# Attention block on one core: a quarter of the block moves issued by GpSimd instead of ScalarE

## The chip, the core and the metric

The kernel runs on one core of a Trainium2 chip. The engines are TensorE (PE, with PEld for its weight loads), VectorE (DVE), ScalarE (ACT), GpSimd (POOL) and SyncE (SP); SP, ACT and POOL can issue DMAs, which run on the core's 16 DMA engines. The metric is the device time of one execution in microseconds.

## What is computed

512 latents attend to 6250 inputs in 8 heads of 64, followed by an output projection, a layer norm, a feed-forward part and a second layer norm:

```python
q = (M @ Wq.T).reshape(e, h, dh).transpose(1, 0, 2)          # e = 512, h = 8, dh = 64
k, v = jnp.split(x @ Wkv.T + bkv, 2, axis=-1)                # n = 6250 inputs of width 256
sim = jnp.where(mask, jnp.einsum('hid,hjd->hij', q, k) * dh ** (-0.5), -1e9)
attn = jax.nn.softmax(sim, axis=-1)
out = jnp.einsum('hij,hjd->hid', attn, v).transpose(1, 0, 2).reshape(e, h * dh) @ Wo.T + bo
m = layer_norm(out + M)
z = layer_norm(jax.nn.relu(m @ W1.T + b1) @ W2.T + b2 + m)
```

All of it is float32. The kernel splits the operands of most products into a high and a low part (names ending in _hi and _lo) and adds three products.

## The kernel before

The inputs are taken in 7 chunks of 896. A chunk is worked on in four pairs of heads, p = 0 to 3, and a pair in four rounds, t = 0 to 3, each a tile of 128 latents; n counts the pairs over all chunks, 28 in all. Every engine walks the same list of steps, `chunk_schedule`, and picks its own kinds, so the list sets each engine's order. The lists are written by hand: `ROUNDS` has one string for each pair and round (`FIRST` for two pairs of the first chunk). Each engine runs its instructions in order, and semaphores tie the engines together. The steps of a pair:

- S: PE makes the scores of a tile for both heads (L890), DVE adds the mask and takes the running minimum into negmax (L734). PE's S of round 0 waits for klo_done, the keys of that pair.
- E: ACT takes the exp (L579). X: DVE transposes 32 x 32 blocks of prob into st (L745), one round later.
- Moves: a 32 x 32 transposition is completed by 16 DMAs that carry blocks from 32 partitions to other 32 (st to pt, 112 KB each). There are two such moves per pair, i = 0 for the tiles of rounds 0 and 1, i = 1 for those of rounds 2 and 3. SP issues 12 of the 16 (kind M, L387), ACT four (kind B, L631). All 16 count on one semaphore, landed[buf]. M0 stands in round 2 and B0 in round 3 of the pair itself; M1 stands in round 0 and B1 in round 1 of the next pair.
- W: PE multiplies pt by the values two pairs later (L944), after waiting for landed. X waits for landed as well, before it writes a half of st again, two and a half rounds after the move was let go.
- Z (round 1, for the pair before): POOL makes drop (L461), ACT alpha (L635), and POOL then updates total twice and acc once (L467 to L472).
- K, H, L (round 1, for the pair after): PE makes the keys, ACT copies them to k_raw (L602), POOL splits them into k_hi and k_lo (L486, L489). J0 and J1 (pair 2): POOL splits the next chunk of x (L499, L501), after SP has loaded it (R, L395). V and C are the values (ACT's copy L588) and outT (ACT's copy L610).
- In pair 3 POOL prepares the next chunk's mask, one tile a round (L442).

So POOL's order in round 1 is: updates of total and acc, in pair 2 J0, then k_hi and k_lo.

Of the kernel before, what the change touches and what calls it, by code (L numbers as in the profile page):

```python
# [15 lines left out]
D = 256  # L16
# [5 lines left out]
QT = E // P  # L22
PAIRS = HEADS // 2
# [16 lines left out]
KEYS_RING = 1  # L40
QUAD = 4
LANES = P // QUAD
PAIR_LANDED = 16 * QUAD * QUAD

# [4 lines left out]

ROUNDS = (
    ('S E0 E1 W0 W1 W2 W3 X M1 R0',
     'S E0 V1 E1 Z K H L X B1',
     'S E0 E1 F W4 W5 W6 C A X M0 Q',
     'S E0 E1 V2 X B0'),
    ('S E0 E1 W0 W1 W2 W3 X M1',
     'S E0 V3 E1 Z K H L X B1',
     'S E0 E1 F W4 W5 W6 C A X M0',
     'S E0 E1 V4 X B0'),  # L60
    ('S E0 V5 E1 W0 W1 X M1',
     'S E0 V6 E1 Z K H J0 L X B1',
     'S E0 E1 F W2 W3 W4 A X R1 M0',
     'S E0 E1 W5 W6 C X B0 J1 I'),
    ('S E0 E1 W0 W1 W2 W3 X M1',
     'S E0 E1 Z F K H L A X B1',
     'S E0 E1 W4 W5 W6 C X M0',
     'S E0 E1 N0 X B0 O'),
)


# [1 line left out]

FIRST = (
    ('S U2 E0 E1 X M1 R0',
     'S E0 E1 Z K H L X B1',
     'S U3 E0 E1 U4 X M0 Q',
     'S U5 E0 E1 U6 X B0'),
    ('S U7 V0 E0 V1 E1 X M1',
     'S E0 E1 Z K H L X B1',  # L80
     'S V2 E0 V3 E1 X M0',
     'S E0 V4 E1 X B0'),
)


def chunk_schedule(first, last):

    out = []
    for p in range(PAIRS):
        for t in range(QT):  # L90
            for word in (FIRST if first and p < len(FIRST) else ROUNDS)[p][t].split():
                kind, i = word[0], int(word[1:] or 0)
                step = (kind, p, i)
                if kind == "S":
                    step = (kind, p, t)
                elif kind == "E":
                    step = (kind, p, (t, i))
                elif kind == "X":
                    step = (kind, p, t - 1) if t else (kind, p - 1, QT - 1)
                elif kind == "V":  # L100
                    step = (kind, 0, i)
                elif kind == "N":
                    if last:
                        continue
                    step = ("V", 1, i)
                elif kind == "U":
                    step = (kind, 0, i)
                elif kind in "WC":
                    step = (kind, p - 2, i)
                elif kind in "FA":  # L110
                    step = (kind, p - 3, i)
                elif kind in "KHL":
                    step = (kind, p + 1, i)
                elif kind in "MB":
                    step = (kind, p - i, i)
                elif kind == "Z":
                    step = (kind, p - 1, i)
# [5 lines left out]
    if last:  # L123
        a, b = PAIRS - 2, PAIRS - 1
        out.extend([("F", 1, 0), ("A", 1, 0), ("N", 1, 0)])
        out.extend([("X", b, 3), ("M", b, 1), ("B", b, 1), ("Z", b, 0), ("I", b, 1), ("O", b, 1)])
        out.extend([("G", 0, 0), ("T", 0, 0), ("D", 0, 0)])
        out.extend([*(("W", a, kt) for kt in range(3)), ("G", 1, 0), ("T", 1, 0), ("D", 1, 0)])
        out.extend([*(("W", a, kt) for kt in range(3, KT)), ("C", a, 0), ("Y", 0, 0), ("F", a, 0), ("A", a, 0), ("N", a, 0)])
        out.extend([("Y", 0, 1), ("Y", 0, 2), ("Y", 0, 3), ("G", a, 0), ("T", a, 0), ("D", a, 0)])  # L130
        out.extend([*(("W", b, kt) for kt in range(KT)), ("C", b, 0), ("Y", 1, 0), ("F", b, 0), ("A", b, 0), ("N", b, 0)])
        out.extend([("Y", 1, 1), ("Y", 1, 2), ("Y", 1, 3), ("G", b, 0), ("T", b, 0), ("D", b, 0)])
        out.extend([("Y", 2, t) for t in range(QT)])
    return out

# [1 line left out]
def build(nc, x, mask, mt, mn, wq, wk, wv, bk, bv, wo, bo, w1, b1, w2, b2, out):  # L137
    with ExitStack() as ctx:
# [99 lines left out]
        exp_done = sem("exp_done")  # L238
        xposed = sem("xposed")
        landed = [sem(f"landed{b}") for b in range(4)]  # L240
        v_filled, v_copied = sem("v_filled"), sem("v_copied")
        f_filled, acc_added = sem("f_filled"), sem("acc_added")
        pv_done = sem("pv_done")
# [187 lines left out]
        def _(pool):  # L431
# [20 lines left out]
            def body(c, sched, parity):  # L452
# [4 lines left out]
                for kind, p, i in sched:  # L457
                    if kind == "Z":
# [11 lines left out]
                        if is_past(n, PAIRS):  # L470
                            pool.wait_ge(acc_added, n - PAIRS + 1)
                        nc.gpsimd.tensor_tensor(by_head(acc[:, own]), by_head(acc[:, own]), per_head(alpha, own), ALU.mult).then_inc(acc_scaled, 1)  # L472
                    if kind == "U" and i % 2 == 1:
                        own = i // 2
                        pool.wait_ge(q_copied, own)
# [68 lines left out]
        def _(act):  # L544
# [26 lines left out]
            def body(c, sched, parity):  # L571
                for kind, p, i in sched:
# [39 lines left out]
                    if kind == "T":  # L612
                        act.wait_ge(aoT_filled, p + 1)
                        nc.scalar.activation(ao2[0][:, p], gather_bank(p), ACT.Identity, bias=bv_sb[:, p:p + 1]).then_inc(aohi, 1)
                    if kind == "B":
                        buf = move_buf(p, i)
                        read = in_register(act, KT * (n - 1)) if is_past(n, 2) else None
                        written = in_register(act, 2 * (QT * n + 2 * i + 2))
                        act.wait_ge(zeroed, 2)
                        if isinstance(n, int) and n == 0:  # L620
                            act.wait_ge(wv_lo, 1)
                            act.wait_ge(wk_lo, 2)
                        if isinstance(n, int) and n < 2:
                            act.wait_ge(q_filled, PAIRS if n else 1)
                        if read is not None:
                            act.wait_ge(pv_done, read)
                        act.wait_ge(xposed, written)
                        for turn in (3,):
                            for a in (0, 2, 1, 3):
                                b = (a + turn) % QUAD  # L630
                                act.dma_start(pt[LANES * b:LANES * b + LANES, buf, a],  # L631
                                              st[LANES * a:LANES * a + LANES, i, b]).then_inc(landed[buf], 16)
                    if kind == "Z":
                        act.wait_ge(drop_ready, n + 1)
                        nc.scalar.activation(alpha[:, p % PAIRS], drop[:, p % PAIRS], ACT.Exp).then_inc(alpha_ready, 1)  # L635
# [47 lines left out]
        def _(dve):  # L683
# [28 lines left out]
            def body(c, sched, parity):  # L712
                final = isinstance(c, int) and c == CHUNKS - 1
                for kind, p, i in sched:
# [24 lines left out]
                    if kind == "X":  # L739
                        g, t2 = i // 2, i % 2  # L740
                        if t2 == 0 and is_past(n, 1):
                            dve.wait_ge(landed[move_buf(p - 1, g)], PAIR_LANDED * moves(c, p - 1))
                        for h in range(2):
                            dve.wait_ge(exp_done, U * n + 2 * i + h + 1)
                            nc.vector.transpose(  # L745
                                st[:, g].rearrange("p b (h k) (t i) -> p h k b t i", h=2, t=2)[:, h, :, :, t2],
                                prob[:, i % 2, h].rearrange("p (k b i) -> p k b i", b=QUAD, i=LANES)).then_inc(xposed, 1)
# [5 lines left out]
                    if kind == "N":  # L753
# [2 lines left out]
                        dve.wait_ge(acc_added, n + 1)  # L756
                        dve.wait_ge(inv_ready, p + 1)
                        nc.vector.tensor_tensor(by_head(acc[:, p]), by_head(acc[:, p]), per_head(inv, p), ALU.mult).then_inc(norm_ready, 1)
                    if kind == "D":
                        dve.wait_ge(aohi, p + 1)  # L760
                        nc.vector.scalar_tensor_tensor(out=ao2[1][:, p], in0=gather_bank(p), scalar=bv_sb[:, p:p + 1], in1=ao2[0][:, p],
                                                       op0=ALU.add, op1=ALU.subtract).then_inc(aolo, 1)
# [50 lines left out]
        def _(pe):  # L813
# [58 lines left out]
            def body(c, sched, parity):  # L872
                banks = bank_plan(c, sched)
                for step in sched:
# [56 lines left out]
                    if kind == "W":  # L931
                        if i == 0:
# [3 lines left out]
                                pe.wait_ge(v_copied, 4)  # L936
                            for g in range(2):
                                pe.wait_ge(landed[move_buf(p, g)], PAIR_LANDED * moves(c, p))
                        if p == 0:
                            pe.wait_ge(v_copied, KT * c + i + 1)  # L940
                        first_buf = move_buf(p, 0)
# [145 lines left out]
```

## Time and profile before

| what | value |
|---|---|
| three runs | 675.67, 677.04, 677.51 us (median 677.04) |
| span of the profiled execution, first to last instruction | 675.9 us |
| PE busy | 628.5 us, 93% |
| DVE busy | 548.6 us, 81% |
| ACT busy | 363.6 us, 54% |
| POOL busy | 255.3 us, 38% |
| block moves | 672 issued by SP, 224 by ACT, 112 KB each |

The profile is of one execution. "Busy" leaves out DMA issues, waits and register work, so ACT's and SP's time for issuing is not in these shares. The attention stage ends at about 545 us, the feed-forward part and the norms follow. In the rows below, "idle before" is time in which an engine had nothing running, with what released it.

### The profile page before, as it was taken

Reading aid. Unit: us, or ns where it says so; the run is one execution under the profiler, and the core shown is the slowest. Engines: PE = TensorE matmul, PEld = TensorE weight load, DVE = VectorE, ACT = ScalarE, POOL = GpSimd, SP = SyncE. Lnnn points to the kernel's source line nnn. Section 1 sums busy time; section 2 is a strip of 40 time slices with the busy share of each in tenths; the row PEclk is TensorE's granted clock in tenths of the full one; section 3 lists DMA queues with packets and bytes.
Section 4 is the critical chain, followed back from the end, with each engine's and each line's share of the span. In section 5 each row is a group of like instructions: output and inputs, shape, how many; then the busy total and the mean of one; then the engine's idle time right before and its main releaser. Section 6 shows DMA issues by size and latency. Waiting matters only on the chain.

```text
span 675.9 us, 10712 instructions
## 1 busy us (share of the span) xinstructions
PE 628.5 (93%) x3382; PEld 393.6 (58%) x3382; DVE 548.6 (81%) x797; ACT 363.6 (54%) x659; POOL 255.3 (38%) x312
## 2 busy tenths in 40 slices
PE   4999999999999999999999999999998786999996
PEld 3775565545565565655555566555654344688884
DVE  4889999999999999899999999899998826333334
ACT  5576566566665566556665565556564313333332
POOL 3662632264224632164226522363212405422224
PEclk9899999999999999999999999999999798899999
DMA  8079889888898899888997999888787981033221
GB/s 286 11 204 224 219 206 257 215 202 219 232 224 202 214 216 244 209 204 210 238 237 182 221 228 232 207 217 213 197 201 182 264 243 67 32 97 99 90 87 62
DMA packets 56099, 128.30 MB, mean 190 GB/s; under 512 B 15856, under 2 KB 20976, under 8 KB 55792
## 3 DMA queue, kind: packets, MB, share of 16 engines
q1 hardware_dynamic: 45296, 101.97, 59.2%
q10 hardware_dynamic: 10752, 25.70, 14.0%
q8 instruction: 25, 0.41, 0.3%
q14 instruction: 26, 0.21, 0.1%
HBM read 23.80 MB, written 1.05 MB: 37 GB/s over the span
## 4 chain that ended last, share of the span: by engine, by line
PE 55%; DVE 16%; SPq 11%; issue 5%; DMA 4%; ACT 4%; POOL 3%; ACTq 2%; DVEq 0%; POOLq 0%
PE tail L944 14%; PE slot L890 12%; SPq L387 10%; DVE st L745 7%; PE slot L1002 7%; PE slot L997 7%; PE tail L816 6%; PE slot L816 6%; DVE prob L734 4%; DMA pt<-st 2%; ACT prob L579 2%; PE tail L953 2%; ACTq L631 2%; DMA wq_raw<-in_wq 1%; PE slot L848 1%
## 5 line engine op out<-in xcount | busy, mean ns | idle before, releaser
L579 ACT ACTIVATE prob<-prob,negmax 128x896 f32<-128x896 f32 x224 | 233.6, 1043 | 199.0 <-DVE negmax L734 192.0
L734 DVE CUSTOM_DVE_ANT_0 prob<-slot,lower,negmax_old 128x896 f32<-128x896 f32 x224 | 246.2, 1135 | 24.8 <-PE slot L890 24.6
L745 DVE STREAM_TRANSPOSE st<-prob 128x896 f32<-128x896 f32 x224 | 235.3, 1089 | 11.5 <-DMA pt<-st 11.3
L944 PE MATMUL tail<-pt,val 128*64 128x512 f32 x784 | 183.9, 606 | 5.9 <-ACT outT_sb L610 4.7
L944 PEld LDWEIGHTS tail<-pt,val 128*64 128x64 f32 x784 | 51.5, 138 | 100.7 <-issue 93.7
L890 PE MATMUL slot<-k_hi,q_hi 64*128 64x448 f32 x448 | 94.6, 416 | 8.2 <-DVE negmax L734 4.3
L890 PEld LDWEIGHTS slot<-k_hi,q_hi 64*128 64x128 f32 x448 | 42.7, 184 | 75.6 <-issue 67.7
L890 PE MATMUL slot<-k_hi,q_lo 64*128 64x448 f32 x448 | 83.4, 364 | 0.0
L890 PE MATMUL slot<-k_lo,q_hi 64*128 64x448 f32 x448 | 83.1, 363 | 0.0
L467 POOL TENSOR_TENSOR total<-total,alpha 128x8 f32<-128x8 f32 x28 | 5.8, 207 | 186.1 <-ACT alpha L635 186.1
L489 POOL TENSOR_TENSOR k_lo<-k_raw,k_hi 128x896 fp32r<-128x896 f32 x27 | 57.1, 2114 | 3.9 <-POOL k_hi L486 0.2
L442 POOL TENSOR_SCALAR lower<-mask_raw 128x896 bf16<-128x896 uint8 x28 | 27.2, 971 | 49.7 <-DVE negmax L734 39.3
L890 PEld LDWEIGHTS slot<-k_hi,q_lo 64*128 64x128 f32 x448 | 43.3, 185 | 3.1
L890 PEld LDWEIGHTS slot<-k_lo,q_hi 64*128 64x128 f32 x448 | 43.2, 186 | 1.3
L524 POOL TENSOR_TENSOR hid_lo<-hid,hid_hi 128x512 fp32r<-128x512 f32 x15 | 20.6, 1371 | 61.6 <-DVE hid_hi L800 61.6
L816 PE MATMUL tail<-wv_hi,x_hi 128*128 128x512 f32 x98 | 35.7, 445 | 6.7 <-ACT val L588 6.6
L579 ACT ACTIVATION_READ_ACCUMULATOR prob<-prob,negmax 128x1 f32 x224 | 41.8, 187 | 0.0
L816 PE MATMUL slot<-x_hi,wk_hi 128*128 128x448 f32 x112 | 33.4, 380 | 8.2 <-ACT x_hi L554 8.2
L800 DVE CAST hid_hi<-hid 128x512 fp32r<-128x512 f32 x15 | 6.4, 427 | 33.3 <-ACT hid L670 33.3
L816 PE MATMUL slot<-x_lo,wk_hi 128*128 128x448 f32 x112 | 32.2, 369 | 0.0
L816 PE MATMUL slot<-x_hi,wk_lo 128*128 128x448 f32 x112 | 32.1, 368 | 0.0
L461 POOL TENSOR_TENSOR drop<-negmax,negmax_old 128x8 f32<-128x8 f32 x28 | 5.7, 205 | 66.3 <-ACT prob L579 65.8
(127 smaller groups left out, 846.0 us busy)
## 6 DMA issues: line engine op xcount, KB each, us to landing
pt<-st SPq DMA_DIRECT2D x672, 112.0 KB, 3.1
pt<-st ACTq DMA_DIRECT2D x224, 112.0 KB, 3.4
w_raw<-in_w SPq DMA_DIRECT2D x32, 256.0 KB, 2.8
x_raw<-in_x SPq DMA_DIRECT2D x13, 448.0 KB, 4.2
mask_raw<-in_mask SPq DMA_DIRECT2D x7, 448.0 KB, 4.8
mt_raw<-in_mt SPq DMA_DIRECT2D x2, 512.0 KB, 7.2
wo_raw<-in_wo SPq DMA_DIRECT2D x1, 1024.0 KB, 6.6
m_res<-in_mn SPq DMA_DIRECT2D x1, 1024.0 KB, 5.4
```

Source lines behind the costliest of these rows:

```text
L387: sp.dma_start(pt[LANES * b:LANES * b + LANES, buf, a], st[LANES * a:LANES * a + LANES, i, b]).then_inc(landed[buf], 16)
L442: nc.gpsimd.tensor_scalar(lower[:, t], mask_raw[:, t], -1.0, -BIG, ALU.add, ALU.mult).then_inc(lower_ready, 1)
L489: nc.gpsimd.tensor_tensor(kst[1][:, p % 2], k_raw[:], kst[0][:, p % 2], ALU.subtract).then_inc(klo_done, 1)
L524: nc.gpsimd.tensor_tensor(hid_split(i + j, j, 1), hid[:, j], hid_split(i + j, j, 0), ALU.subtract).then_inc(hidlo, 1)
L579: nc.scalar.activation(unit, unit, ACT.Exp, bias=negmax[:, p, u:u + 1], scale=-1.0, accum_out=psumrow[:, p, u:u + 1]).then_inc(exp_done, 1)
L734: nc.vector.tensor_tensor_reduce(out=prob[:, i % 2, h].rearrange("p (b n) -> p b n", b=2), in0=slot[:, j, :, :HALF], in1=lower[:, i].rearr ...
L745: nc.vector.transpose(st[:, g].rearrange("p b (h k) (t i) -> p h k b t i", h=2, t=2)[:, h, :, :, t2], prob[:, i % 2, h].rearrange("p (k b ...
L816: last = nc.tensor.matmul(dst, stationary(a, k), moving(b, k), start=(n == 0), stop=(n == len(terms) - 1))
L890: last = nc.tensor.matmul(slot[:, j, b, :HALF], q2[qa][rows(h), p, P * i:P * i + P], key_half(p, b, kb)[rows(h)], start=(part == 0), stop= ...
L944: last = nc.tensor.matmul(outT[DH * h:DH * h + DH], val[:, val_at(i, parity ^ (p < 0)), head(p, h)], moving, start=(i == 0), stop=(i == KT ...
L997: last = nc.tensor.matmul(slot[:, 2, j], w12[a][:, j, k], mT2[b][:, k], start=(i == 0), stop=(i == len(terms) - 1))
L1002: last = nc.tensor.matmul(slot[:, t // 2, t % 2], hid_split(n, j, a)[:, P * t:P * t + P], w2_split(n, j, b), start=first and i == 0, stop= ...
```

## The change

ACT issues no block moves. The step B is gone; a new step D takes its four DMAs per move, and POOL issues them. They count on semaphores of their own, pool_landed[buf], so whoever waits for a move now waits for two counts: 16 x 12 on landed and 16 x 4 on pool_landed. D1 stands in round 1 right behind K, so ahead of L (B1 stood last in the round), and D0 in round 3 where B0 stood. The order of the four DMAs changes from a = 0, 2, 1, 3 to 2, 0, 3, 1. A step that was named D before (the low part of the attention output, on DVE) is renamed AL without other change.

```diff
-PAIR_LANDED = 16 * QUAD * QUAD
+PAIR_LANDED = 16 * QUAD * (QUAD - 1)
+POOL_LANDED = 16 * QUAD
...
-     'S E0 V6 E1 Z K H J0 L X B1',
+     'S E0 V6 E1 Z K D1 H J0 L X',
      'S E0 E1 F W2 W3 W4 A X R1 M0',
-     'S E0 E1 W5 W6 C X B0 J1 I'),
+     'S E0 E1 W5 W6 C X D0 J1 I'),
...
+                    if kind == "D":
+                        n, buf = pair_no(c, p), move_buf(p, i)
+                        pool.wait_ge(wv_lo, 1)
...
+                        if n >= 2:
+                            pool.wait_ge(pv_done, KT * (n - 1))
+                        pool.wait_ge(xposed, 2 * (QT * n + 2 * i + 2))
+                        for turn in (3,):
+                            for a in (2, 0, 3, 1):
+                                b = (a + turn) % QUAD
+                                pool.dma_start(pt[LANES * b:LANES * b + LANES, buf, a],
+                                               st[LANES * a:LANES * a + LANES, i, b]).then_inc(pool_landed[buf], 16)
...
-                    if kind == "B":
...
-                        for turn in (3,):
-                            for a in (0, 2, 1, 3):
-                                b = (a + turn) % QUAD
-                                act.dma_start(pt[LANES * b:LANES * b + LANES, buf, a],
-                                              st[LANES * a:LANES * a + LANES, i, b]).then_inc(landed[buf], 16)
...
                             dve.wait_ge(landed[move_buf(p - 1, g)], PAIR_LANDED * moves(c, p - 1))
+                            dve.wait_ge(pool_landed[move_buf(p - 1, g)], POOL_LANDED * moves(c, p - 1))
...
                                 pe.wait_ge(landed[move_buf(p, g)], PAIR_LANDED * moves(c, p))
+                                pe.wait_ge(pool_landed[move_buf(p, g)], POOL_LANDED * moves(c, p))
```

On POOL, pairs 1 and 2 of a chunk from the update of acc to the split of the second half of x stand like this before (line, operation, result <- inputs, size; x4 is four of a kind in a row):

```order
L472 TENSOR_TENSOR acc<-acc,alpha 128x512
L486 CAST k_hi<-k_raw 128x896
L489 TENSOR_TENSOR k_lo<-k_raw,k_hi 128x896
...
L472 TENSOR_TENSOR acc<-acc,alpha 128x512
L499 CAST x_hi<-x_raw 128x2x448
L501 TENSOR_TENSOR x_lo<-x_raw,x_hi 128x2x448
L486 CAST k_hi<-k_raw 128x896
L489 TENSOR_TENSOR k_lo<-k_raw,k_hi 128x896
L499 CAST x_hi<-x_raw 128x2x448
```

And with the change:

```order
L474 TENSOR_TENSOR acc<-acc,alpha 128x512
L488 DMA pt<-st 32x896 x4
L503 CAST k_hi<-k_raw 128x896
L506 TENSOR_TENSOR k_lo<-k_raw,k_hi 128x896
L488 DMA pt<-st 32x896 x4
...
L474 TENSOR_TENSOR acc<-acc,alpha 128x512
L488 DMA pt<-st 32x896 x4
L516 CAST x_hi<-x_raw 128x2x448
L518 TENSOR_TENSOR x_lo<-x_raw,x_hi 128x2x448
L503 CAST k_hi<-k_raw 128x896
L506 TENSOR_TENSOR k_lo<-k_raw,k_hi 128x896
L488 DMA pt<-st 32x896 x4
```

Four DMA issues have come between the update of acc and the key split (in pair 2 between acc and the split of x), and four more behind the key split, in pair 2 ahead of the second x split.

On ACT, around the alpha of one pair, before:

```order
L588 COPY val<-tail 128x512
L631 DMA pt<-st 32x896 x4
L579 ACTIVATE prob,psumrow<-prob,negmax 128x896 x3
L588 COPY val<-tail 128x512
L579 ACTIVATE prob,psumrow<-prob,negmax 128x896
L635 ACTIVATE alpha<-drop 128x8
L602 ACTIVATE k_raw<-slot,bk_sb 128x896
L631 DMA pt<-st 32x896 x4
```

With the change the same stretch is:

```order
L605 COPY val<-tail 128x512
L596 ACTIVATE prob,psumrow<-prob,negmax 128x896 x3
L605 COPY val<-tail 128x512
L596 ACTIVATE prob,psumrow<-prob,negmax 128x896
L634 ACTIVATE alpha<-drop 128x8
L619 ACTIVATE k_raw<-slot,bk_sb 128x896
```

The two groups of four issues are gone and the rest is in the same order. SP's order does not change.

## Rows read from the trace of the kernel before

**Rows 1.** Busy us and instructions per engine, PEclk, DMA share, GB/s: four pairs.

```profile
385.00:403.16 18.16, 18.16 (x105) 10.85 (x106) 17.46 (x26) 11.26 (x22) 5.75 (x8) 1.00 0.92 228
403.16:421.32 18.16, 18.16 (x106) 10.79 (x106) 17.34 (x26) 11.16 (x22) 4.81 (x7) 1.00 0.89 229
421.32:440.82 19.50, 18.41 (x106) 10.73 (x105) 17.64 (x26) 11.48 (x22) 7.79 (x9) 1.00 0.88 211
440.82:458.56 17.74, 16.78 (x101) 9.71 (x100) 16.93 (x26) 10.52 (x21) 10.67 (x12) 1.00 0.87 210
```

**Rows 2.** Waits from 90 to 530 us: us in total, times, longest.

```profile
ACT prob L579 <- DVE negmax L734: 169.3, 93, 3.3
...
PE tail L816 <- ACT val L588: 6.6, 6, 1.1
...
PE tail L944 <- ACT outT_sb L610: 4.7, 6, 0.8
...
PEld slot L890 <- POOL k_lo L489: 4.2, 5, 0.9
PE slot L890 <- DVE negmax L734: 3.9, 6, 2.0
```

**Rows 3.** Timeline of POOL in pair 1: start, us, line, operation.

```profile
414.53 1.06 POOL L472 TENSOR_TENSOR acc<-acc,alpha 128x512 f32<-128x512 f32 x1
415.54 0.93 POOL L486 CAST k_hi<-k_raw 128x896 fp32r<-128x896 f32 x1
416.61 2.11 POOL L489 TENSOR_TENSOR k_lo<-k_raw,k_hi 128x896 fp32r<-128x896 f32 x1
```

**Rows 4.** Timeline of POOL in pairs 0, 2 and 3.

```profile
398.57 2.12 POOL L489 TENSOR_TENSOR k_lo<-k_raw,k_hi 128x896 fp32r<-128x896 f32 x1
...
438.61 2.10 POOL L489 TENSOR_TENSOR k_lo<-k_raw,k_hi 128x896 fp32r<-128x896 f32 x1
...
442.79 2.10 POOL L501 TENSOR_TENSOR x_lo<-x_raw,x_hi 128x896 fp32r<-128x896 f32 x1
...
452.76 1.06 POOL L472 TENSOR_TENSOR acc<-acc,alpha 128x512 f32<-128x512 f32 x1
...
454.84 2.13 POOL L489 TENSOR_TENSOR k_lo<-k_raw,k_hi 128x896 fp32r<-128x896 f32 x1
```

**Rows 5.** Timeline of PE: first scores of a pair; 449.84: the keys' half.

```profile
403.16 0.48 PE L890 MATMUL slot<-k_hi,q_hi 64*128 64x448 f32 x2
...
421.32 0.48 PE L890 MATMUL slot<-k_hi,q_hi 64*128 64x448 f32 x2
...
440.82 0.47 PE L890 MATMUL slot<-k_hi,q_hi 64*128 64x448 f32 x2
...
449.84 0.56 PE L816 MATMUL slot<-x_hi,wk_hi 128*128 128x448 f32 x2
...
458.56 0.47 PE L890 MATMUL slot<-k_hi,q_hi 64*128 64x448 f32 x2 [0.16 <-DVE negmax L734]
```

**Rows 6.** ACT's block moves (L631): duration ns min/median/max, first and last start.

```profile
L631 ACTq DMA_DIRECT2D pt<-st x224: 514/616/1940, 36.0 to 543.9; - x112
...
DMA to landing us min/median/max: 2.2/3.4/6.2
```

**Rows 7.** Timeline of PE: its waits for ACT, pairs 2 and 3.

```profile
423.89 0.73 PE L816 MATMUL tail<-wv_hi,x_hi 128*128 128x512 f32 x2 [1.09 <-ACT val L588]
...
443.12 1.08 PE L944 MATMUL tail<-pt,val 128*64 128x512 f32 x4 [0.80 <-ACT outT_sb L610]
```

**Rows 8.** Timeline of DVE: the transposes that wait for D1's moves, pair 3.

```profile
459.75 1.11 DVE L745 STREAM_TRANSPOSE st<-prob 128x896 f32<-128x896 f32 x1 [0.27 <-DMA pt<-st]
```

**Rows 9.** Timeline of SP's DMA issues: x load and next block move.

```profile
437.70 0.60 SPq L395 DMA_DIRECT2D x_raw<-in_x  x1
440.96 0.53 SPq L387 DMA_DIRECT2D pt<-st  x1
```

**Rows 10.** DVE's cast by line: busy us, mean ns, idle before.

```profile
L800 DVE CAST hid_hi<-hid 128x512 fp32r<-128x512 f32 x15 | 6.4, 427 | 33.3 <-ACT hid L670 33.3
```

## What the change will do to the time: the prediction

> **What bounds the kernel now.** I read the shares of the engines over one chunk first, then the waits of the stretch in which chunks repeat, then the two engines that the edit touches, instruction by instruction.
>
> One chunk is four pairs, and from PE's first score product of pair 0 (385.00) to that of the next chunk (458.56) it takes 73.56 us [rows 1]. In pairs 0 and 1 PE is busy for all of 18.16 us; in pair 2 it is idle for 1.09 of 19.50 and in pair 3 for 0.96 of 17.74. DVE has 16.9 to 17.6 us of work per pair, ACT about 11 and POOL 5 to 11. So PE sets the pace, DVE is close behind, and ACT and POOL look free. But a share says nothing of when a result must be there.
>
> The waits [rows 2] tell that. ACT waits 169.3 us for DVE's row minima, so ACT is fed by DVE, not short of time. PE waits for others in four places only: the copies of val (6.6) and outT (4.7) by ACT, drained score banks (3.9), and k_lo by POOL (4.2 in the weight loads). The last is the one to watch. POOL is idle more than half of the time and still makes PE wait, because its key split hangs in a chain: DVE's minima of round 1, ACT's alpha, POOL's three updates of total and acc, then k_hi and k_lo, then PE's first score product of the next pair, which stands behind a wait on klo_done and has everything else of PE queued behind it.
>
> How much room that chain has is a subtraction, k_lo's end [rows 3, 4] from the start of PE's next pair [rows 5]:
> - pair 0: 398.57 + 2.12 = 400.69 against 403.16, 2.47 us
> - pair 1: 416.61 + 2.11 = 418.72 against 421.32, 2.60 us
> - pair 2, where the split of half an x chunk (J0) stands ahead of the keys: 438.61 + 2.10 = 440.71 against 440.82, 0.11 us
> - pair 3: 454.84 + 2.13 = 456.97 against 458.56, 1.59 us
>
> **The change part by part.**
>
> *Taken from ACT.* 224 block moves in 56 groups of four; an issue holds ACT's queue for 0.616 us in the median [rows 6], 2.46 us a group. Worth: nothing, or nearly. What ACT does late would have to be waited for. PE's waits for val and outT are 11.3 us together, but those copies stand behind two exps which themselves wait for DVE [rows 2], and the moves follow the copy in the order of ACT. I take 0; if the cover is thinner than I think, the end is the 11.3 us.
>
> *Added to POOL ahead of the keys.* D1 stands between Z and L, so four issues come between POOL's update of acc and k_hi. In pair 1 acc ends at 414.53 + 1.06 = 415.59 and k_hi starts at 415.54 [rows 3]: there is no gap to fill, and k_lo moves by the whole of the four issues. The trace has no DMA that POOL issues, so the price c of one must be bounded. Below: zero, if POOL hands it on and goes ahead. Near: 0.616, the median of the same move on ACT. Above: 1.940, the longest of them [rows 6]. I take 0.93, the time of k_hi, which is POOL's own instruction with one pass over 896 elements [rows 3]: POOL does its work by a program of its own, so a row of POOL's is nearer than one of ACT's queue. Four are 3.72 us.
>
> The Trainium skill ("DMA: Bandwidth & Descriptors", section "Latency and other measured facts") puts the first byte of a DMA at about 0.6 us from the sync and scalar queues and at about 1 us from GpSimd, for the time in which its cores write the descriptors; ACT's 0.616 agrees with the first figure, no row here shows the second, and by it the formula below gives an estimate of 724 us.
>
> Overrun past the room: pair 0 3.72 - 2.47 = 1.25, pair 1 1.12, pair 2 3.61, pair 3 2.13, together 8.11 us per chunk. PE was fully busy ahead of these points, so each is lost on PE, less what PE's own later waits give back. The second V of pair 2 waited 1.09 us for val and the first W of pair 3 waited 0.80 us for outT [rows 7]; when PE comes later, ACT has caught up. The first gives back at most what pair 1 lost, so all of its 1.09, the second 0.80. Net 8.11 - 1.89 = 6.22 us per chunk. Six chunks make 37.3; the last has no J0 and no next chunk, so pairs 0 and 1 alone count there, 2.4. **Sum: +39.7 us.** As a formula for c above 0.65: four overruns are 16c - 6.77, so 6(16c - 8.66) + (8c - 5.07) = 104c - 57.
>
> *Added to POOL in round 3.* D0 follows the update and the keys, and POOL then has nothing due but its wait for the next alpha, so 3.72 us are hidden there. What is queued behind it: in pair 2 the second x split (J1). It ends now at 442.79 + 2.10 = 444.89 [rows 4]; with both groups ahead, k_lo ends at 444.43, D0 at 448.15, and J1 (a cast of 0.93 and the 2.10) ends by 451.3. PE's half of the key product that reads it starts at 449.84 [rows 5], and goes later with its pair by 3.61 - 0.80, to 452.65. So 1.3 us remain; the price is 0, and from c = 1.3 or so it becomes a loss of its own. SP is passed too: its x load waits for x_lo of J0 and now goes out at 437.70, the next block move at 440.96 [rows 9]. 3.72 us later the load goes out at 441.42 and the move behind it is about 1.1 us late, but its reader moves by 2.8 to 3.6 us, so again 0.
>
> *When the moves land.* DVE's transpose of pair 3 that needs the D1 moves starts at 459.75 after a wait of 0.27 us [rows 8]. POOL's update of acc ends there at 452.76 + 1.06 = 453.82 [rows 4]; the fourth issue would start three issues later, at 456.61, and 3.4 us from issue to landing [rows 6] make 460.0. That is 0.3 us behind the reader, and PE, late by 2.13 us at the same place, covers it: DVE's next unit waits for PE anyway. Were POOL's moves 2 us slower to land than ACT's, the transpose would wait that long, and the cover would be just used up.
>
> *The added waits* on pool_landed (PE's first W, DVE's transposes) are met by then. I count them at nothing: PE's is for moves of two pairs ago.
>
> The sum is made on the profiled execution, whose span is 675.9 us; the runs' median is 677.04, 1.1 above, and the page shows nothing around the span, so I add to the median: 677.04 + 39.7 = **716.7**, say 717 us.
>
> **The rivals.**
> - *POOL's issue costs what ACT's does* (c = 0.616, four 2.46 us). Pairs 0 and 1 fit their room; pair 2 overruns by 2.35, pair 3 by 0.87 of which 0.80 comes back. 2.42 x 6 = 14.5, so 691.6 us. For it: the same 112 KB move. Against it: it takes another engine to be exactly as fast in issuing.
> - *A long issue or late landing* (c from 1.2 to 1.94): 104c - 57 is 68 to 145 us, so 745 to 822, with J1 and the transposes as further losers. For it: ACT has single issues that long [rows 6].
> - *POOL's descriptor writing is held up by DVE.* As a mechanism here: each issue waits for the DVE instruction in hand, about 1.1 us, so c is 0.93 + 1.11 = 2.04 and the time 677 + 155 = 832 us. Against it: the transposes take 1.11 us for 896 elements, 0.81 per ns [rows 8], while DVE's cast in the last stage does 512 in 0.427, 1.20 per ns [rows 10], so the moves' stage has none of the faster kind. The Trainium skill ("SBUF — State Buffer", section "SBUF: two separate sides") says that DMAs from GpSimd starve while DVE runs in a mode that takes the shared port pair; by that rule this stage should be spared, and no run yet shows it.
> - *Faster: ACT's late copies were caused by its issues, and POOL's issue does not hold POOL.* Then k_lo stays where it is, and PE's waits for val, outT and drained banks (6.6 + 4.7 + 3.9 = 15.2 us) go: 662 us. It decides from 4c under 0.11 us in pair 2, or, if those 15.2 us do go, from 6 x (4c - 0.11) under 15.2. Against it: ACT's 169.3 us of waiting for DVE, and that POOL ran k_hi without a gap behind acc.
> - *No change:* c so small that pair 2's overrun is under 2 us a run in all, and nothing comes back: 677.
>
> **How the numbers follow.** Forecast with c between 0.8 and 1.2: 0.43. ACT's price or a little over: 0.23. Long issue or late landing: 0.14, held up by DVE 0.04. Faster 0.11, no change 0.05. A measurement of this kernel can tell about 0.3% (2 us) from no change, so faster is 0.11, same 0.05, slower 0.84. The range leaves out the faster case and most of no change, and the tail above c = 1.37, some 0.06, where the formula gives 762. It goes from 682, a quarter of the forecast's c, where pair 2 alone overruns, by 0.8 us, to 762. The forecast's own range is 703 to 745.
>
> **What would show it.** Right: PE's longest wait by far is for k_lo, largest in pair 2; POOL's row of four issues between acc and k_hi is 3 to 5 us; a chunk takes about 80 us; DVE waits for PE more, ACT's queue has no moves. Wrong: k_hi follows acc without a gap although the issues are ahead of it; or DVE's transposes wait for the landing longer than PE for k_lo; or PE's wait for val shrinks while k_lo is on time.

## The result, and the profile after

| | before | with the change |
|---|---|---|
| median, first comparison | 677.27 us (4 runs) | 703.25 us (4 runs, 698.60 to 708.80) |
| ratio, 95% interval | | 1.0385 (1.0332 to 1.0437) |
| median, repeated later | 677.40 us (11 runs) | 701.89 us (6 runs), 1.0370 (1.0336 to 1.0404) |
| span of the profiled execution | 675.9 us | 696.8 us |
| chunk, steady stretch (the sixth) | 73.56 us | 75.37 us |

The change makes the kernel slower by 24.5 to 26 us. 717 us had been forecast, so the sign and the place hold and the size does not. The profiled execution of the changed kernel is its fastest run, +20.9 us, and what follows is read from it; what the other runs have beyond that is taken up under the spread, below. One run of more_issues (706.04 us) fell into a slower state of the chip and is left out of its median.

**The price of an issue.** The group of GpSimd's block moves in the list of the costliest groups (line, engine, operation, count, then busy us, mean ns, idle before):

```profile
L488 POOL DMA_DIRECT2D pt<-st x224 | 112.0, 505 | 13.0 <-DVE st L745 6.4
```

The same line by itself, with minimum, median and maximum in ns and, below, the time from issue to landing in us:

```profile
L488 POOL DMA_DIRECT2D pt<-st x224: 496/496/733, 38.0 to 559.9; - x112
...
DMA to landing us min/median/max: 2.3/3.5/7.3
```

So c is 0.50 us where the sum took 0.93. It is below ScalarE's 0.616 [rows 6]; the landing is the same within 0.1 us in the median. Four issues are 2.0 us. They do stand in the way, as the timeline of POOL in pairs 1 and 2 shows (compare [rows 3, 4]; start, us):

```profile
425.94 1.06 POOL L474 TENSOR_TENSOR acc<-acc,alpha 128x512 f32<-128x512 f32 x1
426.94 2.01 POOL L488 DMA_DIRECT2D pt<-st  x4
428.94 0.94 POOL L503 CAST k_hi<-k_raw 128x896 fp32r<-128x896 f32 x1
430.03 2.13 POOL L506 TENSOR_TENSOR k_lo<-k_raw,k_hi 128x896 fp32r<-128x896 f32 x1
...
445.86 2.00 POOL L488 DMA_DIRECT2D pt<-st  x4
447.86 0.94 POOL L516 CAST x_hi<-x_raw 128x896 fp32r<-128x896 f32 x1
448.89 2.12 POOL L518 TENSOR_TENSOR x_lo<-x_raw,x_hi 128x896 fp32r<-128x896 f32 x1
450.94 0.93 POOL L503 CAST k_hi<-k_raw 128x896 fp32r<-128x896 f32 x1
452.02 2.09 POOL L506 TENSOR_TENSOR k_lo<-k_raw,k_hi 128x896 fp32r<-128x896 f32 x1
```

**The four pairs of a chunk** (columns as in [rows 1]: length, busy time of PE, PEld, DVE, ACT and POOL, then PEclk):

```profile
396.38:414.56 18.18, 18.18 (x104) 10.80 (x105) 17.07 (x26) 10.81 (x22) 11.36 (x19) 1.00 0.84 213
414.56:432.72 18.16, 18.16 (x105) 10.80 (x105) 17.34 (x26) 11.20 (x22) 8.72 (x16) 1.00 0.88 238
432.72:454.16 21.44, 18.48 (x105) 10.74 (x104) 19.58 (x29) 13.47 (x26) 11.20 (x17) 1.00 0.76 191
454.16:471.75 17.59, 16.67 (x98) 9.65 (x98) 15.87 (x23) 9.39 (x17) 13.63 (x19) 1.00 0.83 214
```

Pairs 0 and 1 are as long as before: 2.0 us fit into their room of 2.47 and 2.60. Pair 2 is longer by 1.94 (room 0.11), pair 3 shorter by 0.15. The five chunks 2 to 6 lose 1.1 to 1.8 us each, 1.4 in the mean; this one is the longest. On GpSimd the profile counts DMA issues as busy time, so POOL's column holds them here. The timeline of PE shows what it waits for in this chunk (in brackets: idle before, releaser):

```profile
396.38 0.47 PE L890 MATMUL slot<-k_hi,q_hi 64*128 64x448 f32 x2 [0.63 <-POOL k_lo L506]
...
435.30 0.73 PE L816 MATMUL tail<-wv_hi,x_hi 128*128 128x512 f32 x2 [1.09 <-ACT val L605]
...
454.16 0.47 PE L890 MATMUL slot<-k_hi,q_hi 64*128 64x448 f32 x2 [1.87 <-POOL k_lo L506]
...
471.75 0.47 PE L890 MATMUL slot<-k_hi,q_hi 64*128 64x448 f32 x2 [0.93 <-POOL k_lo L506]
```

The wait of 0.80 us for outT [rows 7] is gone, the 1.09 us for val stays to the hundredth. Over the stretch from 90 to 550 us the waits are (columns as in [rows 2]):

```profile
ACT prob L596 <- DVE negmax L733: 187.6, 98, 3.8
...
PEld slot L890 <- POOL k_lo L506: 22.4, 14, 2.8
...
PE slot L890 <- POOL k_lo L506: 14.2, 12, 1.9
...
DVE st L745 <- DMA pt<-st: 7.9, 13, 1.3
...
PE tail L816 <- ACT val L605: 6.6, 6, 1.1
```

**The end of the program.** The last step of the chain of waits, the activation of the second norm, ends at 687.68 + 0.81 = 688.49 us, and the span is 696.8: 8.3 us lie behind it. Before, the same row is at 672.64 + 0.81 = 673.45, 2.4 us ahead of the end. The two rows, first with the change, then before:

```profile
687.68 0.81 ACT norm L648
...
672.64 0.81 ACT norm L649
```

The DRAIN that closes GpSimd's list runs from 687.33 to 696.56 us, and only semaphore events follow; before it ran from 672.28 to 672.68.

**The sum of the profiled execution.** The first score product of the second chunk starts 6.06 us later than before, that of the last pair 14.31, the last norm ends 15.04 later, the span 20.9: the first chunk 6.1, chunks 2 to 6 7.1, the last chunk 1.1, the tail of attention and the feed-forward part 0.7, the end 5.9.

In the first chunk two things come together: PE waits 3.55 us for k_lo ahead of pair 3 (at 76.39 us), and then its clock falls. It waited 1.56 us there before, so there was no room at all and the whole 2.0 us of the issues count. The two waits, before and after, and the windows around the second (columns as above; PEclk is the first number behind POOL's):

```profile
72.42 0.47 PE L890 MATMUL slot<-k_hi,q_hi 64*128 64x448 f32 x2 [1.56 <-POOL k_lo L489]
...
76.39 0.47 PE L890 MATMUL slot<-k_hi,q_hi 64*128 64x448 f32 x2 [3.55 <-POOL k_lo L506]
...
70.00:76.00 6.00, 2.84 (x18) 1.04 (x14) 5.48 (x8) 3.08 (x7) 5.77 (x5) 1.00 0.56 145
76.00:82.00 6.00, 5.61 (x24) 2.43 (x26) 3.71 (x6) 2.21 (x4) 5.83 (x8) 0.72 1.04 278
82.00:90.00 8.00, 8.00 (x52) 5.30 (x50) 5.88 (x9) 3.31 (x6) 3.01 (x7) 1.00 0.79 185
```

0.72 as a mean over 6 us of the levels 1.0 (2.4 GHz) and 0.5 (1.2 GHz) is 3.4 us at the lower one, 1.7 us of work lost. Before, the same six us are at 1.00.

### The profile page after: what moved, and what is told of

The parts are those of the page before. It is cut to its first block, busy times and chain, and to the rows that moved or that the text cites. A ratio compares the mean times of both kernels' runs of the same rounds, so it can differ in the third digit from the quotient of the medians.

```text
span 696.8 us, 10740 instructions
## 1 busy us (share of the span) xinstructions
PE 629.2 (90%) x3382; PEld 393.3 (56%) x3382; DVE 551.0 (79%) x797; ACT 364.6 (52%) x659; POOL 365.7 (52%) x536
## 4 chain that ended last, share of the span: by engine, by line
PE 37%; POOL 14%; DVE 13%; DMA 12%; SPq 8%; issue 8%; ACT 6%; DVEq 0%; POOLq 0%
DMA pt<-st 11%; PE tail L945 10%; SPq L389 7%; PE slot L998 7%; DVE st L745 7%; PE slot L1003 6%; PE slot L890 6%; ACT prob L596 5%; POOL pt L488 4%; DVE prob L733 4%; POOL k_lo L506 3%; PE tail L816 3%; POOL acc L474 2%; PE slot L816 2%; DMA wq_raw<-in_wq 1%
## 5 line engine op out<-in xcount | busy, mean ns | idle before, releaser
L488 POOL DMA_DIRECT2D pt<-st x224 | 112.0, 505 | 13.0 <-DVE st L745 6.4
```

The costliest lines, as they stand in the source:

```text
L488: pool.dma_start(pt[LANES * b:LANES * b + LANES, buf, a], st[LANES * a:LANES * a + LANES, i, b]).then_inc(pool_landed[buf], 16)
```

## The experiments

The theory: GpSimd's occupancy ahead of k_lo makes the loss in the chunks, and the end is a price of its own. The rivals: DMAs from GpSimd cost wherever they stand (landing, order, added semaphore), or ScalarE's relief counts. The table gives each run against the kernel before on the same chip; the four columns on the right are the shift of the profiled execution against that of before: first score product of chunk 2 (before 89.24) and of the last chunk (458.56), end of the last norm (673.45), and the stretch behind it (2.4 before).

| run | GpSimd's issues | ratio (95% interval) | chunk 2 | last chunk | norm | end, us |
|---|---|---|---|---|---|---|
| one_pool_dma | 1 | 1.0011 (0.9999 to 1.0023) | +1.0 | -0.3 | +0.4 | 2.4 |
| pool_busy | 0 | 1.0018 (1.0000 to 1.0035) | +0.3 | +0.2 | 0.0 | 2.4 |
| pool_busy2 | 0 | 1.0083 (1.0054 to 1.0112) | +3.3 | +5.3 | +5.9 | 2.4 |
| d0_only | 112 | 1.0200 (1.0170 to 1.0230) | +2.7 | +3.3 | +5.9 | 8.6 |
| d1_only | 112 | 1.0309 (1.0285 to 1.0332) | +4.0 | +11.9 | +12.8 | 8.6 |
| first_only | 32 | 1.0075 (1.0049 to 1.0100) | +3.0 | +2.6 | +4.1 | 2.4 |
| steady_only | 184 | 1.0195 (1.0162 to 1.0228) | +0.2 | +9.6 | +13.9 | 5.0 |
| keys_first | 224 | 1.1176 (1.1139 to 1.1213) | +6.8 | +66.5 | +74.7 | 8.3 |
| after_again | 224 | 1.0370 (1.0336 to 1.0404) | +3.1 | +12.6 | +15.5 | 8.3 |
| more_issues | 256 | 1.0304 (1.0263 to 1.0346) | +6.0 | +13.9 | +18.0 | 3.1 |
| pair2_act | 196 | 1.0233 (1.0201 to 1.0264) | +0.3 | +7.2 | +10.7 | 6.3 |
| fits_room | 168 | 1.0119 (1.0096 to 1.0143) | +4.9 | +6.1 | +9.3 | 3.7 |

### One small DMA from GpSimd

```diff
-            sp.dma_start(bv_sb[:], bv).then_inc(bias_in, 16)
...
+            pool.dma_start(bv_sb[:], bv).then_inc(bv_in, 16)
```

> The kernel before, with one thing changed: the 2 KB load of the value bias at the start is issued by GpSimd instead of SyncE, and GpSimd waits for it once. All 224 block moves stay with ScalarE. After the change the program ends about 6 us later beyond its last norm than before, and the question is what that belongs to. Theory (a fixed price at the end of the program as soon as GpSimd has issued any DMA at all): the attention stage unchanged within 0.5 us, the stretch from the last norm's activation to the end of the span 8 us instead of 2.4, the time about 677 + 6 = 683. Rival (the price is in the 224 moves, their number or size, or in the stage): the end stays at 2.4 us, the time 677.

678.62 against 677.83 us; the end stays at 2.4. A fixed price for any use of GpSimd's queue is refuted; the end has to do with the number of issues, or with the moves.

### Idle work in the place of the issues: 0.84 us and 1.56 us

```diff
-     'S E0 V6 E1 Z K H J0 L X B1',
+     'S E0 V6 E1 Z K P H J0 L X B1',
...
+                    if kind == "P":
+                        for part in range(18):
+                            nc.gpsimd.memset(scratch[:, 11 * part:11 * part + 11], 0.0)
```

> The kernel before, ScalarE still issues its block moves, with idle work added: where the changed kernel has the four DMA issues ahead of the key split, GpSimd writes 18 small slices of an unused buffer, together about 2 us. No DMA is issued by GpSimd. Theory (what is lost in the chunks is only that GpSimd is occupied ahead of k_lo): pair 2 of a chunk 1.5 to 2 us longer, the other pairs of the later chunks unchanged within 0.5, PE's wait for k_lo the largest of its waits, the first chunk longer by several us, the end as before; 677 + 9 to 16 = 686 to 693. Rival (the loss comes from DMAs issued by GpSimd: later landing, the other order of the four, the second semaphore, not from the place in GpSimd's order): 677 to 679.

678.56 us: no loss to speak of, which seemed to speak for the rival. But the 18 writes overlap and take 0.84 us, not 2. At that dose pair 2 has to grow by 0.84 - 0.11 = 0.73 and pair 3 to give up to 0.80 back, and that is what its windows show (pairs 2 and 3, 19.50 and 17.74 before):

```profile
421.57:441.79 20.22, 18.43 (x106) 10.70 (x106) 18.38 (x28) 12.20 (x24) 8.54 (x27) 1.00 0.84 202
441.79:458.77 16.98, 16.70 (x99) 9.68 (x100) 16.20 (x24) 9.79 (x19) 11.24 (x30) 1.00 0.92 220
```

So the same was done with 48 writes (of 4 elements):

> The kernel before with idle work added on GpSimd ahead of the key split, in the place of the four DMA issues: 48 small writes to an unused buffer. Eighteen took only 0.84 us (one every 41 to 44 ns), and pair 2 of a chunk grew by 0.8 and pair 3 gave it back; 48 make 2.0 us, the time of the four issues. No DMA is issued by GpSimd. Theory (the loss in the chunks is GpSimd's occupancy ahead of k_lo and nothing else): pair 2 longer by 1.9 us, pair 3 shorter by 0.4, so 1.5 us a chunk over six chunks, the first chunk longer by 2 to 4, and the end as before: 677.8 + 11 to 13 = 689 to 691. Rival (part of the loss comes from the moves landing later, their order or the added semaphore): clearly less per chunk than the 1.4 us of the changed kernel, 678 to 684.

They took 1.56 us instead of the 2.0 expected, by the timeline of POOL:

```profile
439.25 1.56 POOL L485 MEMSET scratch<- 128x4 f32 x48
```

684.10 us. Over chunks 2 to 6 pair 2 grew by 1.33 to 1.71 us, 1.48 in the mean, for an overrun of 1.56 - 0.11 = 1.45; pair 3 gave back 0.8 to 1.3. With 0.84, 1.56 and 2.0 us ahead of k_lo, pair 2 has 0.7, 1.5 and 1.9 more. No DMA is needed for this growth of pair 2. The forecast of the whole missed, 684.10 against 689 to 691, and the rival had named 684 as the upper end of its range: a chunk lost 0.4 us, not 1.5. But 1.56 us stay within the 1.59 of pair 3, where the 2.0 us of the issues do not, so the working gives only 1.45 - 0.80 = 0.65 for this dose. That the rest of the changed kernel's 1.4 us is occupancy as well rests on that working and was not run at 2.0 us. PE's wait for k_lo before pair 3 of the first chunk and the fall of the clock behind it come here too (3.3 us by chunk 2).

### Which of the two moves

In these and the later runs GpSimd and ScalarE share the moves; one condition differs. ScalarE's share counts on act_landed, and B0 and B1 stand where they stood before.

```diff
+        def on_pool(n, g):
+            return g == 0
...
-                    if kind == "D":
+                    if kind == "D" and on_pool(pair_no(c, p), i):
...
+                    if kind == "B" and not on_pool(n, i):
```

> The changed kernel, but only the first move of each pair (i = 0, GpSimd's issues in round 3) goes to GpSimd; ScalarE issues the second (i = 1, round 1) as before, on a semaphore of its own. Theory (round 3's issues are hidden, round 1's are the ones that delay k_lo): the chunks as before within 0.3 us each, only the end of the program later by about 6 us: 683, and PE's wait for k_lo as before, about 4 us in the weight loads. Rival (any block move from GpSimd costs, by landing later or by sharing a queue): about half of the change's loss in the chunks as well, 688 to 692.

The end is as expected, 8.6 us. The chunks after the first lose 0.5 us in all (+2.7 to +3.3) and the waits for k_lo stay small (5.3 us in the weight loads): round 3's issues are hidden, as forecast, although DVE's transposes wait longer for moves to land (15.6 us, 7.9 in the changed kernel). 691.15 and not 683: the profiled execution has 2.7 us by the second chunk, 0.8 in the last chunk and 1.8 in the tail. Of the 2.7, 2.0 are there at its first score product, at 19.72 us, before any move has gone out, so no move made them. The rival named that time, but for a loss in the chunks that is not there.

```diff
-            return g == 0
+            return g == 1
```

> The changed kernel, but only the second move of each pair (i = 1, the four issues in round 1 ahead of the key split) goes to GpSimd; ScalarE issues the first (i = 0, round 3) as before, on a semaphore of its own. Theory (round 1's issues delay k_lo, and the end of the program is a fixed price): nearly all of the change's loss, 698 to 704; pair 2 of a chunk about 1.9 us longer, PE's wait for k_lo as in the changed kernel. Rival (both halves cost alike): 688 to 692.

698.03 us; chunks 2 to 6 lose 7.9 us, as much as with the full change (7.1), and PE waits 13.8 us for k_lo (14.2 in the changed kernel). The theory holds. The two halves together exceed the whole mainly because both pay the end, 6.2 us.

### The first chunk, and the rest

```diff
-            return g == 0
+            return n < PAIRS
```

> The changed kernel, but GpSimd issues the moves of the first chunk alone (8 groups, 32 issues); ScalarE issues the 24 pairs after that, on a semaphore of its own. Theory A (the loss of the first chunk, 6 us, is its own, and the end's 6 us come from any use of GpSimd's queue by block moves): 6 us by the second chunk, nothing in the chunks behind it, end 8 us past the last norm: 690. Theory B (the end's price grows with the number of DMAs that GpSimd has issued; one small DMA cost nothing): 6 us by the second chunk, end 3 to 4 us past the last norm: 685.

683.24 us, nearer theory B. Nothing is lost behind the first chunk (+3.0 to +2.6), and 32 issues leave the end at 2.4 us: the end depends on the number of issues. The first chunk cost 3.0 here, 6.1 in the one and 3.1 in the other execution of the full change. Of these 3.0 us between two executions of the same kernel 1.8 are there when pair 2 starts, and 1.6 of them in pair 0 (17.61 and 16.05 us long), which ends before GpSimd's first issue. What the change itself does there is in pairs 2 and 3: 3.9 to 5.1 us in these executions and in d1_only, nothing in d0_only, so it goes with round 1's issues.

```diff
-            return g == 0
+            return PAIRS <= n < PAIRS * CHUNKS - 1
```

> The changed kernel, but ScalarE issues the moves of the first chunk and of the last pair; GpSimd issues those of the 23 pairs between (184 issues). Theory: the first chunk as before within 1 us, chunks 1 to 5 longer by about 1.4 us each as in the changed kernel, the last by 1.1, the end 8 us past the last norm, and the tail about 1 us shorter than in the changed kernel: 677.8 + 8.3 + 6.2 = 692. Rival (the first chunk's loss is a delay that comes at the first use of the queue, wherever that is): the same 6 us appear in the second chunk instead, 698.

692.80 us as expected, by other terms: the end costs less (5.0 us), and the first chunk in which GpSimd issues loses 3.7 us, later ones 0.9 to 1.7. There, too, PE's clock fell behind the stall of pair 2 (0.72 in the mean from 150 to 155 us). The 6 us of the rival are not there. That a part of the loss goes with the first use, wherever it is, may be; one execution does not show it.

### The keys ahead of the issues

```diff
-     'S E0 V6 E1 Z K D1 H J0 L X',
+     'S E0 V6 E1 Z K H J0 L D1 X',
```

(and so in the other pairs)

> The changed kernel with the four issues of round 1 moved behind the key split on GpSimd, so that k_lo is on time and the moves go out later. Theory (k_lo is what the chunks lose by, and the moves have some room): PE's wait for k_lo back to about 4 us, DVE's transposes wait 1 to 2 us longer per pair for the landing, which PE's pace covers in part; the chunks gain about 1 us each over the changed kernel, 690 to 697. Rival (the landing binds as soon as the moves are later by the 3 us of the key split): the transposes' waits pass on to PE, 700 to 715, slower than the changed kernel.

758.67 us: the rival, and far beyond its own number. PE's waits for k_lo shrink, from 14.2 and 22.4 us to these two rows of the waits (90 to 550 us), and three others grow past them:

```profile
ACT prob L596 <- DVE negmax L733: 219.3, 86, 8.0
...
DVE st L745 <- issue: 63.0, 22, 6.5
...
PE tail L945 <- DMA pt<-st: 38.6, 14, 4.7
...
PEld slot L890 <- POOL k_lo L506: 9.0, 5, 1.8
...
PE slot L890 <- POOL k_lo L506: 4.6, 5, 0.9
```

DVE's transposes wait before they write st again, and PE's products with pt wait for the landing; the mean granted clock falls to 0.936. "issue" means that the profile names no releaser; the two counts of a move are what the code waits for there. The landings in the trace name the count: in one chunk the last of SP's twelve DMAs lands at 499.71 us, the last of GpSimd's four at 506.78, and DVE's transpose starts at 506.86, PE's product at 506.91. The moves of round 1 have hardly any time to give. The key split takes 3 us, and in pair 2 the split of x stands ahead as well and makes it 6; the time is 80.0 us above the kernel before, instead of 24.5 to 26.

### The spread, and the end

> The changed kernel itself, for the spread of its times beside the others on the same chip. Theory (the spread is how often TensorE's granted clock falls to half after a stall): over the runs, span and mean granted clock go together, 0.001 of the mean clock for about 0.7 us, and the spread is wider than that of the kernel before. Rival: the spans differ at the same mean clock.

Six runs with spans of 697.2 to 704.0 us at mean clocks of 0.979 to 0.970: the longer ones tend to have the lower clock, but 699.7 and 704.0 both have 0.973, and 697.2 and 697.3 have 0.979 and 0.974. The clock goes with a part of the spread, not all of it. The rest stays open, and with it the 4 to 5 us that the medians lie above the profiled execution.

```diff
+            def more(first, end):
+                for k in range(first, end):
+                    pool.dma_start(scratch[:, PAIRS * k:PAIRS * k + PAIRS], bv[:LANES]).then_inc(extra, 16)
```

(the changed kernel with 32 such issues where GpSimd is idle after the attention stage)

> The changed kernel with 32 more DMAs on GpSimd's queue, each of 512 bytes in 32 rows to an unused buffer, issued in GpSimd's idle time after the attention stage: 256 issues instead of 224. So far the stretch from the last norm's activation to the end of the span is 2.4 us with 0, 1 and 32 issues by GpSimd, 8.6 with 112, 5.0 with 184, 8.3 with 224. Theory (each issue leaves 0.082 us to be cleared at the end, but 116 of them are cleared in one go during the run when enough have gathered): 256 - 2 x 116 = 24 are left, 2 us, which lies beside other closing work: the end is 2.4 us and the time 6 us below the changed kernel, although more is issued. Rival (the price rises with the number, scattered by something else): the end 9 to 11 us, the time 1 to 3 us above the changed kernel.

696.92 against 701.89 us for the changed kernel in the same comparison, 5.0 less (the intervals of the two ratios just touch), and the end 3.1 us instead of 8.3, with 32 issues more. The rival, which had it longer, is refuted. The theory has the direction but not the size: it said 24 left and an end of 2.4; by the drain (below) it is 44.

### Only where there is room

```diff
-            return g == 0
+            return not (g == 1 and n % PAIRS == 1)
```

> The changed kernel, but the four issues in round 1 of pair 2 (where k_lo had only 0.11 us of room) are ScalarE's again, on a semaphore of its own; GpSimd issues 196. Theory (each pair loses what the 2.0 us of issues exceed its room): pair 2 as before, the next pair 0 late by 2.0 - 1.59 = 0.4, so 0.4 us a chunk; the first chunk within 1 us of before; 80 issues left at the end, 5.8 us instead of 2.4; about 677.8 + 2.5 + 0.7 + 3.4 = 684 to 685. Rival (the stall moves to the other pairs): over 1 us a chunk, 690 or more.

692.66 us, 8 more than expected. Pair 2 of a chunk is as long as before within 0.5 us, but the last chunk starts 7.2 us late. 3.8 of them come at one place, from pair 3 of chunk 5 to pair 1 of chunk 6, and the timeline of POOL shows what is there:

```profile
381.37 1.06 POOL L482 TENSOR_TENSOR acc<-acc,alpha 128x512 f32<-128x512 f32 x1
384.47 2.02 POOL L496 DMA_DIRECT2D pt<-st  x4 [2.05 <-issue]
386.49 0.95 POOL L511 CAST k_hi<-k_raw 128x896 fp32r<-128x896 f32 x1
387.58 2.08 POOL L514 TENSOR_TENSOR k_lo<-k_raw,k_hi 128x896 fp32r<-128x896 f32 x1
```

This group begins with GpSimd's 129th issue, and the engine stands for 2.05 us ahead of it, with k_lo queued behind. Another 3.5 us come between the start of the last chunk and the last norm, where 0.7 were expected. Waits for the landing grew (15.7 us at the transposes, 7.9 in the changed kernel); what they cost of this is open.

```diff
-            return g == 0
+            return not (g == 1 and n % PAIRS in (1, 2))
```

> As the run with pair 2's issues on ScalarE, and those in round 1 of pair 3 as well, so that GpSimd issues only where k_lo has more room than the issues take; 168 issues by GpSimd. Theory (GpSimd's issues cost nothing where they fit the room): every chunk as before within 0.3 us, 52 issues left at the end, 3.5 us instead of 2.4; 678 to 681. Rival (the relief of ScalarE is worth something once k_lo is on time): below the time before, 672 to 676.

685.52 us. Chunks 2 to 6 lose 1.1 us in all, so the theory holds there: where the issues fit the room, they cost next to nothing, and no gain from ScalarE's relief shows. The rival's time is not reached. The miss is elsewhere: the profiled execution, the longest of the six (688.26 us), has 4.9 us in the first chunk and 3.2 from the last chunk to the last norm; the end is 3.7 us (3.5 expected). In the first chunk DVE's transposes wait for moves to land, 3.80 us ahead of a pair that had waited 0.64 before (timeline of DVE, same columns):

```profile
58.86 2.10 DVE L771 STREAM_TRANSPOSE st<-prob 128x896 f32<-128x896 f32 x2 [3.80 <-DMA pt<-st]
```

The move that came last is not GpSimd's, whose four had landed by 53.76 us, but SP's: its twelfth DMA lands at 58.84, and the transpose starts behind it. Why it took so long is open. The 129th issue stands here in round 3, where k_lo is not behind it:

```profile
429.60 1.99 POOL L496 DMA_DIRECT2D pt<-st  x4 [2.65 <-issue]
```

None of the runs comes below the kernel before.

## Why the prediction was right or wrong

- *k_lo is the point, and pair 2 the place.* Right. PE's longest waits are for k_lo, the room per pair as subtracted (2.47, 2.60, 0.11, 1.59) says which pair pays, and idle work alone reproduces the growth of pair 2. The signs with sizes missed: four issues take 2.0 us, not 3 to 5, and a chunk 75.4, not about 80.
- *The price c, 0.93 us.* Wrong, and the step that failed: 0.50 measured. The choice of POOL's own one-pass instruction as the nearest row was worse than ScalarE's row for the same move, and the rival built on that row (0.616, 691.6 us, a chance of 0.23) has what the chunks do: pairs 0 and 1 fit, pair 2 and pair 3 overrun. With c = 0.50 the working itself gives 1.89 for pair 2, 0.41 for pair 3, less 0.80: 1.5 us a chunk, 9 us in all, 686 us. Chunks 2 to 6 measured 7.1, 1.4 each. By the Trainium skill ("DMA: Bandwidth & Descriptors", section "Latency and other measured facts", about 1 us from GpSimd and 0.6 from the sync and scalar queues for the first byte) the estimate was 724. That is a time to the first byte, while c is the time for which an issue holds its engine, so the agreement with ScalarE's 0.616 in the prediction set two different things side by side; the issue's 0.50 and the landing medians, 0.1 us apart, show no difference of that size here, and the measurement decides.
- *The give-back.* Half right. outT's 0.80 us came back, val's 1.09 did not: pair 1 lost nothing, so PE did not come later there.
- *Round 3, J1 and SP at nothing.* Right in the steady stretch (d0_only: 0.5 us over five chunks), wrong at the close: the last chunk's 1.1 us stand in its pair 0 and come with round 3's moves (0.8 in d0_only, none in d1_only).
- *The landing at nothing.* Right as placed (DVE's transposes wait 7.9 us for moves, 7.3 before), with the narrow margin that the prediction named; keys_first shows what lies past it.
- *The end of the program.* Missed: 5.9 us that no row of before contains.
- *The first chunk.* Mis-sized: it was counted like the other five, 1.5 at the measured c, and 3.1 and 6.1 were measured. The room was read in the sixth chunk; in the first there is none ahead of pair 3, and a stretch of PE's clock at 1.2 GHz follows.
- *ScalarE's relief at 0.* Right: PE's wait for val is 6.6 us before and after, and the chunks of fits_room gain nothing.
- *DVE holding up the descriptors.* It did not happen: an issue takes 0.496 us in the median and 0.733 at most over 224 issues, and the landing is that of ScalarE's moves. By the rule of the Trainium skill that DMAs from GpSimd starve while DVE runs in a mode that takes the shared port pair ("SBUF — State Buffer", section "SBUF: two separate sides"), this stage should be spared, and the trace agrees.

Two errors ran against each other: c was too dear by 31 us in the sum (39.7 against 9), and 12 us of the profiled execution were not in it (the end 5.9, the first chunk 4.6 beyond its share, the last chunk 1.1, the tail 0.7). With c right and the rest as it was, the forecast would have been 686 us, 17 from the 703 measured, and 717 is 14 from it. That 703 stands at the lower edge of the forecast's own 703 to 745 is luck: that range asked for a c of 0.8 to 1.2.

## What to carry to other kernels

Before moving an instruction onto an engine that is half idle, subtract at each place where another engine waits: the end of that engine's result from the start of its reader. In the steady stretch here an edit cost what it exceeded that room, pair by pair, and next to nothing below it. Bound an unseen issue by the same transfer on another engine first, and look at the first pass of a loop and the end of the program separately, since the steady stretch tells nothing of them.

## What was not expected

- GpSimd's closing DRAIN grows with its DMAs: in the trace's records it takes 0.40 us with no issue, 0.49 with 1, 3.03 with 32 and 9.56 with 112, 0.082 us for each. In every profiled execution with a longer end, what the drain takes beyond 3.4 us is what the end has beyond 2.4.
- It doesn't go on growing: 4.66 with 168, 7.27 with 196, 5.97 with 184, 9.23 with 224. At 0.082 each this is 52, 84, 68 and 108 issues, 112 to 116 fewer than were made. And in all seven profiled executions with more than 128 issues the 129th starts after GpSimd has stood idle, for 2.05 to 3.09 us; in the changed kernel no other issue of chunks 2 to 6 has 0.3. That some 112 to 116 are cleared together ahead of it fits both; it is an inference from these counts. more_issues, whose 32 added DMAs are small, fits it in part: its drain is 4.00, which is 44 left and 212 fewer than were made, where two clearings of 116 would be 232.
- The pause can land on the critical path or not: in pair2_act it stood ahead of k_lo, in the changed kernel and fits_room in round 3. In which round it falls depends on which moves GpSimd issues.
